# Early-fusion embedding layer, one core: weighted sum by step of four heads, four shifted buffers, six raw buffers, lead 22, all engine programs unrolled

## What was changed

The weighted sum works on one step (4 slots, 128 or 68 columns) instead of two, in two visits of three tiles by four heads each, in slots 3 and 1 of a group of four. The probabilities' buffers shrink to half, a fourth shifted buffer and two more raw pairs are added, position scores run 22 slots ahead, `turn_heads` moves two slots earlier, a load of a shifted step waits only for the raw pairs that it reads, and the loops over batches become Python loops.

```diff
@@ -126,17 +126,13 @@
 SLOTS_B = UNITS * SLOTS_U
 HALF_Q = STEPS // 2 * ROWS
 STEPS_B = UNITS * STEPS
-THIRD = 2 * GROUP
-THIRDS_U = SLOTS_U // THIRD
-THIRDS_B = UNITS * THIRDS_U
-LEAD = 18
+LEAD = 22
 LAG = 2
-PV_FROM = 2
-COLS = 2 * ROWS
+VISIT = TILES // 2
 PAIR = 2
-RAW_RING = 4
+RAW_RING = 6
 PAIRS_B = SLOTS_B // PAIR
-SHIFT_RING = 3
+SHIFT_RING = 4
 
 EARLY_EMB, EARLY_TURN, EARLY_SQUARE = 4, 8, 16
 FIN_STEPS = 8
@@ -145,7 +141,7 @@
 
 
 AT_PROJ = (4, 5, 27, 29)
-AT_HEADS = (9, 10, 11)
+AT_HEADS = (7, 8, 9)
 AT_BACK = (14, 15)
 AT_OUT = (16, 17)
 AT_LOW = 26
@@ -199,7 +195,8 @@
         raw = [sb(f"raw{i}", [ROWS, PAIR, SEQ + 1]) for i in range(RAW_RING)]
         shifted = [sb(f"shifted{i}", [ROWS, GROUP, SEQ]) for i in range(SHIFT_RING)]
         top = sb("top", [ROWS, GROUP])
-        probs_t = [sb(f"probs_t{i}", [128, GROUP, TILES, COLS]) for i in range(2)]
+        probs_all = sb("probs_t", [128, 2, GROUP, TILES, ROWS])
+        probs_t = [probs_all[:, i] for i in range(2)]
         out_t = [sb(f"out_t{g}", [128, SEQ]) for g in range(UNITS)]
 
         tok_w = sb("tok_w", [128, KP, CH])
@@ -213,7 +210,7 @@
         w_up = sb("w_up", [LOW, HID])
         minus_half = sb("minus_half", [TP, TILES])
 
-        early = probs_t[1][:].rearrange("p h j n -> p (h j n)")
+        early = probs_all[:].rearrange("p i h j n -> p (i h j n)")
         pe_t = early[:, 0:SEQ]
         w_pos = early[:, 720:720 + CH]
         fc1_t = early[:, 1024:1024 + HID]
@@ -367,7 +364,7 @@
                 alone(sp)
 
                 last = 2 * (k + (1 if t < STEPS - 1 else 0)) + 1
-                for w in range(last - RAW_RING + 1, last + 1):
+                for w in range(2 * k, last + 1):
                     sp.wait_ge(raw_stored[w % RAW_RING], count(b, 16 * PAIRS_B // RAW_RING, 16 * (w // RAW_RING + 1)))
                     alone(sp)
                 rows = dram["raw"][g, :, SEQ:SEQ + SEQ_MOVED * SEQ].rearrange("h (n m) -> n h m", m=SEQ)
@@ -419,11 +416,8 @@
                         load_q(b + 1, 1, 0)
                         load_k(b + 1, 0)
 
-            batch(0)
-            with sp.Fori(1, BATCH - 2) as b:
+            for b in range(BATCH):
                 batch(b)
-            batch(BATCH - 2)
-            batch(BATCH - 1)
 
         @block.gpsimd
         def _(pool):
@@ -473,7 +467,7 @@
 
             def spread_v(b, g):
                 pool.wait_ge(emptied["v"], reached("v", b, 1))
-                if (used := count(b, THIRDS_B, THIRDS_U * (g - 1))) is not None:
+                if (used := count(b, STEPS_B, STEPS * (g - 1))) is not None:
                     pool.wait_ge(weighed, used)
                 alone(pool)
                 pool.tensor_copy(v_ones[g][:, :, :, 0:DH],
@@ -575,11 +569,8 @@
                 if next_:
                     spread_v(b + 1, 0)
 
-            batch(0)
-            with pool.Fori(1, BATCH - 2) as b:
+            for b in range(BATCH):
                 batch(b)
-            batch(BATCH - 2)
-            batch(BATCH - 1)
             add_bias(BATCH - 1)
             fin_center(BATCH - 1)
             fin_normalize(BATCH - 1)
@@ -646,7 +637,7 @@
             def turn_heads(b, c, bank=None):
 
                 bank = fill("heads", b, c, bank)
-                pe.wait_ge(out_read, count(b, THIRDS_B, THIRDS_B))
+                pe.wait_ge(out_read, count(b, STEPS_B, STEPS_B))
                 for i in range(2):
                     for g in range(UNITS):
                         at = (i * UNITS + g) * 128
@@ -732,27 +723,28 @@
                                         ident[0:rows, 0:rows])
                 last.then_inc(turned, 1)
 
-            def weigh(b, m, j):
-
-                u = m // THIRDS_U
-                cols_ = rows_of(m * 2 % STEPS) + rows_of(m * 2 % STEPS + 1)
-                if j == 0:
-                    pe.wait_ge(expd, count(b, SLOTS_B, THIRD * (m + 1)))
-                    if (used := count(b, THIRDS_B, m)) is not None:
+            def weigh(b, k, j0):
+
+                u, cols_ = k // STEPS, rows_of(k % STEPS)
+                if j0 == 0:
+                    pe.wait_ge(expd, count(b, SLOTS_B, GROUP * (k + 1)))
+                    if (used := count(b, STEPS_B, k)) is not None:
                         pe.wait_ge(out_read, used)
                     pe.wait_ge(v_spread, count(b, UNITS, u + 1))
-                for hh in range(GROUP):
-                    last = pe.matmul(ps_out[hh * VW:(hh + 1) * VW, 0:cols_], v_ones[u % UNITS][:, j, hh, :],
-                                     probs_t[m % 2][0:TP, hh, j, 0:cols_], start=(j == 0), stop=(j == TILES - 1))
-                if j == TILES - 1:
+                for j in range(j0, j0 + VISIT):
+                    for hh in range(GROUP):
+                        last = pe.matmul(ps_out[hh * VW:(hh + 1) * VW, 0:cols_], v_ones[u % UNITS][:, j, hh, :],
+                                         probs_t[k % 2][0:TP, hh, j, 0:cols_], start=(j == 0), stop=(j == TILES - 1))
+                if j0 + VISIT == TILES:
                     last.then_inc(weighed, 1)
 
             def tail(b, n):
                 if exists(b, n - LAG, SLOTS_B):
                     turn(b, n - LAG)
-                j = n % THIRD - PV_FROM
-                if 0 <= j < TILES and exists(b, n - THIRD, SLOTS_B):
-                    weigh(b, n // THIRD - 1, j)
+                if n % GROUP == 3 and exists(b, n - GROUP, SLOTS_B):
+                    weigh(b, n // GROUP - 1, 0)
+                if n % GROUP == 1 and exists(b, n - 2 * GROUP, SLOTS_B):
+                    weigh(b, n // GROUP - 2, VISIT)
 
             def side_jobs(b, n):
 
@@ -834,7 +826,7 @@
             for b in range(BATCH):
                 batch(b)
             last_b = BATCH - 1
-            for n in range(SLOTS_B, SLOTS_B + THIRD):
+            for n in range(SLOTS_B, SLOTS_B + GROUP + 2):
                 tail(last_b, n)
             pe.wait_ge(summed, BATCH * SLOTS_B)
             for c in range(3):
@@ -946,31 +938,30 @@
                               ).then_inc(raw_stored[w % RAW_RING], 16)
 
             def exponentials(b, n):
-                m, t, hh = n // THIRD, n // GROUP % STEPS, n % GROUP
+                k, t, hh = n // GROUP, n // GROUP % STEPS, n % GROUP
                 rows = rows_of(t)
                 act.wait_ge(turned, count(b, SLOTS_B, n + 1))
-                if n % THIRD == 0:
-                    if (used := count(b, THIRDS_B, m - 1)) is not None:
+                if hh == 0:
+                    if (used := count(b, STEPS_B, k - 1)) is not None:
                         act.wait_ge(weighed, used)
-                at = t % 2 * ROWS
-                act.activation(probs_t[m % 2][0:TP, hh, :, at:at + rows].rearrange("p (a b) n -> p a b n", a=2),
+                act.activation(probs_t[k % 2][0:TP, hh, :, 0:rows].rearrange("p (a b) n -> p a b n", a=2),
                                tiles3(ps_turn, ROWS)[0:TP, :, :, 0:rows], ACT.Exp, scale=SCALE).then_inc(expd, 1)
 
-            def read_out(b, m):
-                g, k = m // THIRDS_U % UNITS, m * 2 % STEPS
-                cols_ = rows_of(k) + rows_of(k + 1)
-                act.wait_ge(weighed, count(b, THIRDS_B, m + 1))
-                if k == 0:
-                    if (used := count(b, 3, 3 * (m // THIRDS_B))) is not None:
+            def read_out(b, k):
+                g, t = k // STEPS % UNITS, k % STEPS
+                rows = rows_of(t)
+                act.wait_ge(weighed, count(b, STEPS_B, k + 1))
+                if t == 0:
+                    if (used := count(b, 3, 3 * (k // STEPS_B))) is not None:
                         act.wait_ge(filled["heads"], used)
-                act.activation(out_t[g][:, k * ROWS:k * ROWS + cols_], ps_out[:, 0:cols_],
+                act.activation(out_t[g][:, t * ROWS:t * ROWS + rows], ps_out[:, 0:rows],
                                ACT.Copy).then_inc(out_read, 1)
 
             def tail(b, n):
+                if n % GROUP == 2 and exists(b, n - 2 * GROUP - 2, SLOTS_B):
+                    read_out(b, n // GROUP - 2)
                 if exists(b, n - LAG, SLOTS_B):
                     exponentials(b, n - LAG)
-                if n % THIRD == 0 and exists(b, n - 2 * THIRD, SLOTS_B):
-                    read_out(b, n // THIRD - 2)
 
             def side_jobs(b, n):
                 before, next_, after = exists(b - 1), exists(b + 1), exists(b + 2)
@@ -1045,13 +1036,10 @@
                     square(1)
                 if n >= LEAD - 2:
                     take_normed(1, n - LEAD + 2)
-            batch(0)
-            with act.Fori(1, BATCH - 2) as b:
+            for b in range(BATCH):
                 batch(b)
-            batch(BATCH - 2)
-            batch(BATCH - 1)
             last_b = BATCH - 1
-            for n in range(SLOTS_B, SLOTS_B + THIRD + 1):
+            for n in range(SLOTS_B, SLOTS_B + GROUP + 3):
                 tail(last_b, n)
             for a in range(2):
                 take_back(last_b, a, free[(3, 0)[a]])
@@ -1260,11 +1248,8 @@
```

(5 more changed lines are left out.)

## What the kernel has to compute

```python
# x (8,3,224,224), x_txt (8,512); 128 channels, 8 heads of 16, 196 + 512 = 708 tokens
h = concat([patches16(x) @ tok_w.T + tok_b, txt_w[x_txt]], axis=1)          # (8, 708, 128)
y = layernorm(h)
q, k, v = split_heads(y @ Wqkv);  p = split_heads(sinusoidal_pe(708, 128) @ Wpos)
content   = einsum("bhnd,bhmd->bhnm", q + u_bias, k)
pos_score = relative_shift(einsum("bhnd,mhd->bhnm", q + v_bias, p))
attn = softmax((pos_score + content) / 4)
h = h + einsum("bhnm,bhmd->bhnd", attn, v) @ Wproj + bproj
z = layernorm(h)                       # then a Haar wavelet feed-forward on pairs of rows and channels
h = h + haar_inverse(gelu(interp(ll) @ fc1_w.T + fc1_b) @ fc2_w.T + fc2_b, lh, hl, hh)
```

## The kernel as it stood

| | before |
|---|---|
| time, median of 3 | 978.94 us |
| the profiled execution | 976.25 us, span 974.3 us |
| TensorE matmul busy | 856.2 us, 88% |
| VectorE / ScalarE / GpSimd busy | 730.6 / 690.6 / 260.1 us |
| DMA | 292.48 MB, mean 300 GB/s |
| instructions | 20513 |
| mean granted TensorE clock | 0.956 of full speed |
| chain that ended last | TensorE 54%, VectorE 14%, DMA 14%, ScalarE 8%, issue 7% |

### Profiler output for the unedited kernel

One profiled execution on the slowest core, in us unless ns is written; L12 is line 12 of the kernel. 1 busy time (PEld: TensorE's weight loads), 2 busy tenths in 40 slices (PEclk: granted clock), 3 DMA queues, 4 the chain that ended last, 5 costly groups with the idle time before them and its releaser, 6 DMA issues.

```text
span 974.3 us, 20513 instructions
## 1 busy us (share of the span) xinstructions
PE 856.2 (88%) x7026; PEld 542.9 (56%) x7026; DVE 730.6 (75%) x1395; ACT 690.6 (71%) x992; POOL 260.1 (27%) x207
## 2 busy tenths in 40 slices
PE   3559899899999999999999999999999989999844
PEld 2325555565665566565655666565666656565533
DVE  4228678788788878877788888888787876889641
ACT  2357677777877787877877877877878786785421
POOL 6524013422135312432135311432131310102012
PEclk9669999999999999999999999999999999999985
DMA  4599999999899999999899999999899998998200
GB/s 125 130 350 362 355 337 303 365 360 339 268 355 360 335 310 279 374 362 306 276 338 368 347 312 285 379 354 321 271 355 364 330 319 264 381 347 311 80 16 15
DMA packets 130429, 292.48 MB, mean 300 GB/s; under 512 B 15754, under 2 KB 35832, under 8 KB 130352
## 3 DMA queue, kind: packets, MB, share of 16 engines
q1 hardware_dynamic: 73776, 150.72, 47.3%
q10 hardware_dynamic: 49152, 130.70, 37.5%
q0 software_dynamic: 7424, 9.97, 3.5%
HBM read 139.12 MB, written 133.58 MB: 280 GB/s over the span
## 4 chain that ended last, share of the span: by engine, by line
PE 54%; DVE 14%; DMA 14%; ACT 8%; issue 7%; POOL 1%; ACTq 1%; SPq 0%; DVEq 0%; POOLq 0%
PE ps_turn L730 15%; PE ps_out L745 10%; DMA s_shifted<-scratch_raw 10%; PE ps_key L718 9%; DVE s_shifted L1205 8%; PE ps_pos L706 7%; ACT s_raw L936 3%; DMA scratch_raw<-s_raw 3%; PE ps_side L682 2%; DVE s_shifted L1209 2%; PE ps_side L635 2%; PE ps_side L692 2%; ACT s_probs_t L956 1%; PE ps_side L642 1%; ACT s_hidden L927 1%
## 5 line engine op out<-in xcount | busy, mean ns | idle before, releaser
L1205 DVE CUSTOM_DVE_ANT_0 s_shifted<-ps_key,s_shifted 128x708 f32<-128x708 f32 (+1 forms) x384 | 342.6, 892 | 144.6 <-PE ps_key L718 121.2
L956 ACT ACTIVATE s_probs_t<-ps_turn 118x768 f32<-118x768 f32 (+1 forms) x384 | 292.2, 761 | 108.2 <-PE ps_turn L730 100.3
L936 ACT ACTIVATE s_raw<-ps_pos 128x708 f32<-128x708 f32 (+1 forms) x375 | 285.7, 762 | 69.8 <-PE ps_pos L706 63.0
L730 PE MATMUL ps_turn<-s_ident,s_shifted 128*118 128x128 f32 (+1 forms) x2304 | 300.1, 266 | 13.9 <-ACT s_probs_t L956 11.1
L730 PEld LDWEIGHTS ps_turn<-s_ident,s_shifted 128*118 128x118 f32 (+1 forms) x2304 | 256.4, 137 | 55.5 <-issue 23.1
L1209 DVE TENSOR_SCALAR s_shifted<-s_shifted,s_top 128x708 f32<-128x708 f32 (+1 forms) x384 | 273.7, 713 | 13.7
L718 PE MATMUL ps_key<-s_k_pack,s_q_pack 96*128 96x354 bf16 (+1 forms) x768 | 182.7, 319 | 29.7 <-DVE s_top L1205 27.7
L706 PE MATMUL ps_pos<-s_pos_pack,s_q_pack 99*128 99x354 bf16 (+1 forms) x750 | 181.1, 323 | 19.7 <-ACT s_raw L936 13.1
L745 PE MATMUL ps_out<-s_probs_t,s_v_ones 118*32 118x256 f32 (+1 forms) x2304 | 176.3, 380 | 0.6 <-ACT s_probs_t L956 0.6
L718 PEld LDWEIGHTS ps_key<-s_k_pack,s_q_pack 96*128 96x128 bf16 (+1 forms) x768 | 68.1, 101 | 99.2 <-DVE s_top L1205 65.5
L706 PEld LDWEIGHTS ps_pos<-s_pos_pack,s_q_pack 99*128 99x128 bf16 (+1 forms) x750 | 60.2, 103 | 99.2 <-issue 56.3
(11 more groups left out here) (157 smaller groups left out, 665.7 us busy)
## 6 DMA issues: line engine op xcount, KB each, us to landing
scratch_raw<-s_raw ACTq DMA_DIRECT2D x160, 709.0 KB, 7.8
s_shifted<-scratch_raw SPq DMA_DIRECT2D x80, 1416.0 KB, 11.1
scratch_raw<-s_raw ACTq DMA_DIRECT2D x32, 443.1 KB, 6.9
s_shifted<-scratch_raw SPq DMA_DIRECT2D x16, 885.0 KB, 8.1
s_k_pack<-s_parts SPq DMA_DIRECT2D x96, 88.5 KB, 5.5
s_patches<-patches POOLq DMA_DIRECT2D x8, 588.0 KB
s_q_pack<-s_parts SPq DMA_DIRECT2D x96, 48.0 KB, 5.6
s_q_pack<-s_parts SPq DMA_DIRECT2D x96, 40.5 KB, 6.9
```

Source lines behind the costliest of these rows:

```text
L730: last = pe.transpose(tiles3(ps_turn, ROWS)[0:TP, j // 3, j % 3, 0:rows], shifted[n // GROUP % SHIFT_RING][0:rows, hh, j * TP:(j + 1) * TP ...
L936: act.activation(raw[w % RAW_RING][0:rows, hh, 1:SEQ + 1].rearrange("p (a n) -> p a n", a=2), bank[0:rows, :, 0:HALF], ACT.Copy).then_inc( ...
L956: act.activation(probs_t[m % 2][0:TP, hh, :, at:at + rows].rearrange("p (a b) n -> p a b n", a=2), tiles3(ps_turn, ROWS)[0:TP, :, :, 0:row ...
L1205: dve.tensor_tensor_reduce(out=both, in0=ps_key[0:rows, :, 0:HALF], in1=both, scale=1.0, scalar=-3.0e38, op0=ALU.add, op1=ALU.max, accum_o ...
```

## A guess before measuring

The prediction took TensorE to bound the steady part. Savings of 13 us in the weighted sum over 8 batches, about 2 at the end and some 1 at the start gave 979 - 16 = 963 us, range 948 to 985.

## On the chip

About level: a run takes 0.4% less time than it did.

| | before | after |
|---|---|---|
| time, median of 20 runs each | 982.54 us | 977.62 us |
| range of the runs | 975.46 to 988.09 | 973.40 to 980.79 |
| ratio | | 0.996, 95% interval 0.9942 to 0.9979 |
| the profiled execution | 976.25 us, span 974.3 us | 978.65 us, span 976.1 us |
| TensorE matmul busy | 856.2 us, 88% | 859.3 us, 88% |

The kernel became 0.4% faster, some 5 us. The profile shown of before is one of its quickest executions (976 us where the median of 20 is 983), so the two spans must not be compared; stretches of the same kind can.

A forecast was written before the change was run, and what follows sets the result against it.

The forecast's parts named there:

- the unrolled loops: Loops over batches written out as Python loops: taken as nothing.
- the deeper buffers: Added shifted buffer and raw pairs: answer DMA waits, but TensorE's longest steady wait is for VectorE; given nothing.
- TensorE bounds the steady part: Steady batches: TensorE busy 103.83 of 110 us, VectorE and ScalarE with over 20 us to spare.
- The price of the weighted sum: TensorE's weighted sum: 1.7 ns a column, 0.14 us fixed per run of groups; 1.6 us less a batch, 13 over 8.
- The step that failed: Steady slots: uneven visits may lengthen TensorE's wait for VectorE, 17.4 us in 660; given nothing.
- Start and end: Last weighted sum, 3.78 us, about 2 us less; four more position scores ahead of the first slot, some 1 us.
- The strongest way to the other side: Fixed 0.14 us paid for every group: TensorE 5 us more a batch, about 1,015 us; slower by over 0.5% had 0.16.

## Looking back

### What the prediction had right, and the step that failed

The forecast was 963 us, 16 us less than before; measured were 977.6 us against 982.5, 5 us less. The time lies inside the range given (948 to 985), but the gain is a third of what was forecast, and 0.4% falls into the class "within 0.5%", to which the forecast gave 0.10. **The main cause:** the weighted sum now comes in every other slot, in runs of three groups (visits). That saved TensorE work, and all of the saving and more came back as waits in the slots left without a visit, where ScalarE and VectorE need longer than TensorE. With the visits and the unrolled programs alone the kernel took 984.35 us, with the unrolled programs alone 977.17. That the kernel became faster all the same was luck: two parts that the forecast had put at nothing, the unrolled loops and the deeper buffers, gave some 5 us each.

**TensorE bounds the steady part: true, but not by its own work alone.** It is busy 104 of 110 us before and after. In the profile, though, a matmul that waits 0.2 us behind the one ahead of it hardly makes TensorE idle. Take the time from the start of each job of TensorE to the start of the next, call the 10th percentile of each kind its own time and the rest a wait; by that estimate some 46 of the 439 us of four steady batches were waits already before.

**The price of the weighted sum: right for a visit, too low for what a change costs.** The forecast charged 0.14 us fixed for each run of groups and so 0.79 us for a visit of three groups of 128 columns. The trace after has 0.79. Over four batches the weighted sum's own time fell by 7.2 us (78.2 to 71.0), 1.8 a batch where 1.6 were forecast. But the side jobs' own time fell too, by 4.6 us (68.4 to 63.8), which the forecast did not have. And with the same groups spread over twice as many visits, 24 more a batch, the weighted sum took 4.0 us a batch more and the side jobs 2.2. That is 0.26 us for each visit, more than the 0.14 taken. The Trainium skill, page "TensorEngine Tiling (Array Packing)", section "Key Properties", states that tiles of the array operate independently and that changing the tiling mode drains TensorE. By that rule the fixed part is paid for each change between the weighted sum's narrow tiles (118x32) and the full array, and not for each group; the trace agrees, by the 0.26 us for each added visit, and by the 0.79 us for three groups in one.

**The step that failed: "visits in only every other slot make the slots uneven and may lengthen it, so I give nothing for it".** The wait meant was TensorE's for VectorE, and it was set to nothing together with the buffers. The wait that grew was another one, that of the transposes for ScalarE's exponential: over four batches it rose from 8.9 to 19.6 us. With the visits and the unrolled programs but the old buffers and lead, the kernel took 7 us more than with the unrolled programs alone (6 by the ratios to the kernel before), where the visits were forecast at 13 us less. Slots without a visit leave TensorE 1.4 us of work, while ScalarE (passes of 0.76 and 0.81 us) and VectorE (0.9 and 0.6 us) need about 1.6 and 1.5, and the transposes and the key scores each have one bank, which TensorE can't refill before its reader is done. Two trials bear the cause out. When the six tiles were spread over all four slots, 25 us more of TensorE's own work in four batches lengthened them by 6.7 us only, because the waits fell from 50.1 to 30.6. And when in the kernel before, its loops written out, the old weighted sum was merely grouped two tiles to a visit, all jobs' own time fell by 19.4 us in four batches, the waits rose by 18.0, and the time stayed (975.95 against 977.17 us).

**The deeper buffers and the lead: given nothing, worth 5 to 7 us.** The forecast said that they answer DMA waits and that TensorE's longest wait is for VectorE. But VectorE was itself late for shifted steps, by 7.6 us between 230 and 670 us before and by none after. The wait of the key scores fell from 24.4 to 18.7 us in four batches with the fourth buffer and the longer lead, and was 25.9 with the visits and the old buffers. By these the kernel went from 984.35 us to 977.62. The buffers alone would not have done it: with the old lead and the new buffers it took 998.11 us. A wait for an engine has to be followed one step further, to what that engine waits for.

**The unrolled loops: taken as nothing, worth about 5 us.** Alone they gave a ratio of 0.9953 (0.9916 to 0.9989). By which mechanism is open. The granted clock of those runs averages 0.952 against 0.948 for the kernel before, and by an estimate from the runs some half of the 5 us goes with it.

**Start and end: forecast 3 us less, came out as more.** The last weighted sum did shrink, from 3.78 us to 1.41. But a visit of 0.79 us and the wait for the copy between the two, 0.44 us, are now on the path ahead of it, so that 1.1 us were won there and not 2. The stretch from the last batch but one to the end took 91.8 us instead of 90.6; with the visits spread evenly it took 89.6, so the uneven slots may count there too. At the start the first batch came 3.4 us later in the profiled execution (235.0 against 231.6 us). The queries' load stood behind a fourth shifted step in SyncE's program, left at 81.55 us instead of 72.78, and stopped ScalarE for 6.2 us. Issued first, it took 5 us off the start of that execution, and 1.5 us off the median, which is within the intervals.

**The sum of the parts.** The ratios to the kernel before in turn: unrolled 0.9953, with the visits 1.0015, with buffers and lead 0.996. So the loops gave 5 us, the visits took 6, and the buffers and the lead gave 5 back; each step is uncertain by 4 to 5 us. **The strongest way to the other side,** 1,015 us if each group paid the fixed cost, did not happen: the groups inside a visit run without it. The absolute forecast also started from 979 us, a median of three runs, where 20 runs have 982.5.

### What to carry to other kernels

When one engine is busy 95% of a loop and the others 80%, look at the single slot, not at the batch: if work is moved from one slot to the next, each slot must still be as long as the other engines' work and the handover of each single-buffered bank, or the saved time becomes a wait that the busy time does not show. Price such a change by the longer of the two in each slot. When a prefetch is made deeper, look at what stands behind it in the same issuing program, and lengthen the lead of its producer with it.

### What was not expected of the hardware

- TensorE's waits of 0.1 to 0.25 us inside a chain hide in the records: its busy time in 110 us was 103.83 before and 104.16 after, though its own work was 3 us a batch less.
- Each added visit, a change to the narrow tiles of the weighted sum and back, cost 0.26 us, a third of it in the jobs around (24 more a batch: 4.0 us in the weighted sum, 2.2 in the side jobs).
- Writing out the programs of four engines, with TensorE's already written out, gave 5 us of 983 (ratio 0.9953), and no wait in the trace answers to it.
- With the DMAs at a share of 1.03 and 384 GB/s in the start, six small loads of queries (40.5 KB each), the last issued by 85.8 us, held ScalarE until 99.1 us, some 13 us; the median of such a load from issue to landing is 6.3.
